# First gate/up pair of each token group in its own order, with the remainder's chain moved into pair 1 and x loaded ahead of weights

### Which function is being tuned?

```python
gate = lora_add(einsum('bnh,fh->bnf', x, W_gate), x, A_gate, B_gate)   # F = 2752, H = 1024, RANK = 16
up   = lora_add(einsum('bnh,fh->bnf', x, W_up), x, A_up, B_up)
act  = silu(gate) * up
down = lora_add(einsum('bnf,hf->bnh', act, W_down), act, A_down, B_down)
result = einsum('bsd,od->bso', down, base_w) + base_b + 2.0 * routed_lora(down)   # top 2 of 8 experts
return x + result
```

### What does the change do?

In words: ScalarE and VectorE get a routine `first_pair` each for pair 0, with an order of its own. The second half of the adapters' product gets its own tile (`phl2`, laid over half of `t_tmp`), so that both halves can be split ahead of `t_lora`. The remainder's silu, product and split, and the split of the down adapters, go from pair 0 into pair 1, and the matmul that uses the remainder into pair 2. On the load queue, x goes ahead of the weights at the start, pair 1's weights go ahead of the down adapters (`adn_units`), which take other raw buffers. In group 0 the splits of x come before those of the sums of x. A one-column silu is issued before the work starts and late in group 0. In the down projection two small steps come one product later.

```diff
-U_REM, U_AGU, U_ADN = 0, 1, 4
+U_REM, U_AGU, U_ADN = 0, 1, 6
...
 def gate_unit(i):
-    return 2 if i == 0 else 6 + 2 * (i - 1)
+    return 2 + 2 * i if i < 2 else 4 + 2 * i
...
+        t_tmp_at = place[0]
         t_tmp = sb("t_tmp", [P, 4, TOK], fp32)
+        phl2 = at("phl2", [P, 2, TOK], f32r, t_tmp_at + 2 * TOK * 4)
+        rem_act = [t_tmp[0:64, 2 + t] for t in range(2)]
...
             sp.dma_start(ids[:], idx).then_inc(idx_full, 16)
+            x_plains(0, 0)
             unit(0, U_REM, w_stream[W_REM])
-            x_plains(0, 0)
+            x_plains(0, 1)
             sp.wait_ge(id_step, 4)
             which[0] = adapters(0)
             agu_unit(0, which[0])
-            x_plains(0, 1)
-            gate_up(0, 0)
             x_plains(0, 2)
+            unit(0, gate_unit(0), w_stream[W_GU])
+            x_plains(0, 3)
             sp.dma_start(to_split_sb[:], to_split).then_inc(const_full, 16)
+            unit(0, up_unit(0), w_stream[W_GU + 1])
             sp.dma_start(kept_sb[:], kept).then_inc(const_full, 16)
             b_group(0, 0, which[0])
-            x_plains(0, 3)
             for s in range(SUPERS):
-                adn_units(s, which[s])
                 if s > 0:
                     sp.wait_ge(slab_used, s * OPS)
                     x_sum(T2)
                     x_sum(T4)
+                gate_up(s, 1)
+                if s > 0:
                     sp.wait_ge(slab_used, s * OPS + O_GU)
                     x_sum(T3)
-                gate_up(s, 1)
                 b_group(s, 1, which[s])
+                adn_units(s, which[s])
                 for i in range(2, FT):
                     gate_up(s, i)
                     if i % 2 == 1:
@@ -697,7 +703,7 @@
 
             def p_high(s, t):
                 ae.wait_ge(slab_used, s * OPS + O_AGU + t + 1)
-                rnd(phl[:, 0], ps_p[t][:]).then_inc(p_hi, 1)
+                rnd((phl2 if t else phl)[:, 0], ps_p[t][:]).then_inc(p_hi, 1)
 
...
                 if i >= 1:
-                    ae.wait_ge(pdn_done, s * ENTRIES + i + 1 if i > 1 else s * ENTRIES + 2)
+                    ae.wait_ge(pdn_done, s * ENTRIES + (i + 1 if i > 1 else 1))
                 else:
                     ae.wait_ge(t_ready[T3], HK * (s + 1))
                 src = Y[i % 2] if t else X[i % 2]
@@ -727,31 +733,69 @@
                 rnd(dn(t, 0, h), src).then_inc(dn_hi, 1)
 
             def rem_silu_part(t):
...
+            warm_silu()
+            x_plains(0, 0)
             hi(0)
             hi(1)
-            x_plains(0, 0)
             hi(2)
             hi(3)
             x_plains(0, 1)
-            for g in (T2, T1, T4):
-                x_sum(0, g, 0)
+            x_plains(0, 2)
             hi(4)
-            x_plains(0, 2)
-            for g in (T2, T1, T4):
-                x_sum(0, g, 1)
+            x_plains(0, 3)
             hi(5)
-            x_plains(0, 3)
-            x_sum(0, T2, 2)
-            x_sum(0, T2, 3)
-            x_sum(0, T1, 2)
-            x_sum(0, T1, 3)
...
+            for g in (T2, T1, T4):
+                for kk in range(HK):
+                    x_sum(0, g, kk)
+            p_high(0, 0)
+            p_high(0, 1)
...
+            def first_pair(s):
+                op = s * OPS + O_GU
+                n = FT * s
+                ae.wait_ge(slab_used, op + 1)
+                if s > 0:
+                    ae.wait_ge(stored[0], 16 * 2 * s * RES_USES[0])
+                else:
+                    ae.wait_ge(const_ready, 1)
+                rnd(X[0], ps_a[0][:]).then_inc(copied, 1)
+                for kk in range(HK):
+                    x_sum(s, T3, kk)
+                r_high(s, 0)
+                for j in range(4, 8):
+                    hi(op + j)
+                ae.wait_ge(slab_used, op + turn(0, S2) + 1)
+                rnd(Y[0], ps_a[0][:]).then_inc(copied, 1)
+                r_high(s, 1)
+                hi(op + 8)
+                ae.wait_ge(summed, 3 * n + 1)
+                ae.activation(X[0], X[0], ACT.Silu).then_inc(silu_done, 1)
+                hi(op + 9)
+                hi(op + 10)
+                ae.wait_ge(slab_used, op + turn(0, S3) + 1)
+                if s > 0:
+                    ae.wait_ge(stored[2], 16 * 2 * s * RES_USES[2])
+                rnd(Z, ps_a[0][:]).then_inc(copied, 1)
+                hi(op + 11)
+                ae.wait_ge(summed, 3 * n + 3)
+                ae.activation(Y[0], Y[0], ACT.Silu).then_inc(silu_done, 1)
...
+                    if i == 1:
+                        b_entry(s, 2)
+                        ae.wait_ge(rem_done, s + 1)
+                        rem_silu_part(0)
+                        rem_silu_part(1).then_inc(rem_silu, 1)
+                        act_high(s, 0, 0)
+                    act_high(s, i - 1, 1)
+                    if i == 1:
+                        adapters_down(s)
                     hi(op + 1)
...
+                    if i == 1:
+                        for t in range(2):
+                            ae.wait_ge(rem_gated, 2 * s + t + 1)
+                            rnd(phl[0:64, t], rem_act[t]).then_inc(rem_hi, 1)
...
+                    if i == FT - 1:
+                        op_high(s, 0)
+                        op_high(s, 1)
...
+                            if nxt and t == 1:
+                                warm_silu()
...
+                ve.wait_ge(rem_ready, 2 * s + 2)
...
+                q = phl2 if t else phl
+                low_part(q[:, 1], ps_p[t][:], q[:, 0]).then_inc(p_ready, 1)
...
+            x_sums_first(0)
             lo(0)
             lo(1)
-            x_sums_first(0)
             x_plains(0, 0)
             lo(2)
             lo(3)
             x_sums_first(1)
             x_plains(0, 1)
-            for g in (T2, T1, T4):
-                x_sum(0, g, 0)
-            lo(4)
             x_sums_first(2)
             x_plains(0, 2)
-            for g in (T2, T1, T4):
-                x_sum(0, g, 1)
-            lo(5)
-            calc_s1(0, 0)
+            lo(4)
             x_sums_first(3)
             x_plains(0, 3)
-            calc_s2(0, 0)
-            x_sum(0, T2, 2)
-            x_sum(0, T2, 3)
-            calc_s4(0, 0)
-            x_sum(0, T1, 2)
-            x_sum(0, T1, 3)
...
+            lo(5)
+            calc_s1(0, 0)
+            calc_s2(0, 0)
+            calc_s4(0, 0)
+            p_low(0, 0)
+            p_low(0, 1)
+            for kk in range(HK):
+                x_sum(0, T2, kk)
...
+            def first_pair(s):
+                op = s * OPS + O_GU
+                r_low(s, 0)
+                lo(op + 4)
+                calc_s3(s, 0)
+                for kk in range(HK):
+                    x_sum(s, T3, kk)
+                lo(op + 5)
+                add_gate(s, 0)
+                r_low(s, 1)
+                if s == 0:
+                    for kk in range(HK):
+                        x_sum(0, T4, kk)
+                lo(op + 6)
+                lo(op + 7)
+                calc_s1(s, 1)
+                add_fifth(s, 0)
+                lo(op + 8)
+                calc_s2(s, 1)
+                calc_s3(s, 1)
+                lo(op + 9)
+                lo(op + 10)
+                add_third(s, 0)
+                lo(op + 11)
+                calc_s4(s, 1)
...
-                calc_s3(s, 0)
...
+                if s > 0:
+                    p_low(s, 0)
+                    p_low(s, 1)
+                else:
+                    for kk in range(HK):
+                        x_sum(0, T1, kk)
+                first_pair(s)
...
+                    gate_tail(s, i - 1)
+                    lo(op)
+                    if i == 1:
+                        b_entry(s, 2)
+                        for t in range(2):
+                            ve.wait_ge(rem_silu, s + 1)
+                            ve.tensor_tensor(rem_act[t], rem_act[t], ps_rem[t][64:P, :], ALU.mult).then_inc(rem_gated, 1)
+                    act_low(s, i - 1, 0)
+                    if i > 1:
                         lo(op + 1)
-                    else:
-                        gate_tail(s, i - 1)
-                        lo(op)
-                        act_low(s, i - 1, 0)
+                    act_low(s, i - 1, 1)
+                    if i == 1:
+                        adapters_down(s)
                         lo(op + 1)
-                        act_low(s, i - 1, 1)
-                        if i % 2 == 0:
-                            sums_odd(s, i // 2 - 1)
+                    if i % 2 == 0:
...
+                    if i == 1:
+                        for t in range(2):
+                            ve.wait_ge(rem_hi, 2 * s + t + 1)
+                            low_part(phl[64:P, t], rem_act[t], phl[0:64, t]).then_inc(rem_ready, 1)
...
+                    q = phl2 if t else phl
                     for which in range(2):
-                        mm(ps_t[t][which][:], cgu[:, which], phl[:, 0], start=True)
-                        last = mm(ps_t[t][which][:], cgu[:, which], phl[:, 1], stop=True)
```

(179 more changed lines are left out.)

### What did one profiled run look like?

One profiled execution on the slowest core, in us unless ns is written; L12 is line 12 of the kernel. 1 busy time (PEld: TensorE's weight loads), 2 busy tenths in 40 slices (PEclk: granted clock), 3 DMA queues, 4 the chain that ended last, 5 costly groups with the idle time before them and its releaser, 6 DMA issues.

```text
span 1630.2 us, 19850 instructions
## 1 busy us (share of the span) xinstructions
PE 1595.7 (98%) x7004; PEld 1298.4 (80%) x7004; DVE 1051.6 (65%) x1725; ACT 685.7 (42%) x1210; POOL 144.3 (9%) x241
## 2 busy tenths in 40 slices
PE   5899999999999999999998999999999999999999
PEld 4688888888887888877886888888888788888777
DVE  8766666666668986554547666666666787555442
ACT  5534444434445454343335434444434454444321
POOL 0000000000000132001100000000000000000011
PEclk9999999999999999999999999999999999999999
DMA  5333333333357655545543333333333754335342
GB/s 195 104 104 108 101 108 103 105 110 104 111 195 245 205 188 178 174 158 179 193 144 105 109 106 105 107 110 110 111 110 110 245 181 149 109 118 168 97 162 84
DMA packets 92613, 224.39 MB, mean 138 GB/s; under 512 B 12578, under 2 KB 14754, under 8 KB 92514
## 3 DMA queue, kind: packets, MB, share of 16 engines
q1 hardware_dynamic: 74994, 165.69, 32.1%
q0 software_dynamic: 17520, 57.42, 9.6%
HBM read 173.78 MB, written 49.28 MB: 137 GB/s over the span
## 4 chain that ended last, share of the span: by engine, by line
PE 93%; DVE 4%; DMA 1%; issue 1%; ACT 0%; SPq 0%; DVEq 0%; ACTq 0%
PE bank L1429 93%; DVE xr L951 1%; DMA raw<-in_w_stream 1%; DVE w L951 1%; DMA x_tile<-in_x_t 0%; DVE phl L951 0%; PE bank L1662 0%; DVE r_mv L1100 0%; DVE adn L951 0%; DVE x_tile L1016 0%; DVE ev L1263 0%; DVE ev L1118 0%; DVE ev L1247 0%; DVE x_tile L1011 0%; ACT w L638 0%
## 5 line engine op out<-in xcount | busy, mean ns | idle before, releaser
L1429 PE MATMUL bank<-xr,w 128*128 128x512 f32 x6232 | 1461.5, 391 | 25.3 <-DVE xr L951 18.1
L1429 PEld LDWEIGHTS bank<-xr,w 128*128 128x128 f32 x6232 | 1172.4, 188 | 279.5 <-issue 20.3
L951 DVE TENSOR_TENSOR w<-raw,w 128x512 fp32r<-128x512 f32 (+1 forms) x266 | 180.8, 682 | 214.1 <-ACT w L638 213.8
L638 ACT ACTIVATE w<-raw 128x512 fp32r<-128x512 f32 (+1 forms) x266 | 164.3, 621 | 251.7 <-PE bank L1429 247.2
L951 DVE TENSOR_TENSOR w<-s_tmp,w 128x512 fp32r<-128x512 f32 x168 | 115.5, 688 | 192.1 <-ACT w L638 192.1
L638 ACT ACTIVATE ev<-bank 128x512 f32<-128x512 f32 x142 | 83.9, 597 | 256.7 <-PE bank L1429 256.6
L638 ACT ACTIVATE w<-s_tmp 128x512 fp32r<-128x512 f32 x168 | 104.9, 626 | 118.5 <-PE bank L1429 60.3
L951 DVE TENSOR_TENSOR xr<-x_tile,xr 128x512 fp32r<-128x512 f32 x216 | 152.0, 723 | 1.2 <-ACT xr L638 1.2
L638 ACT ACTIVATE xr<-x_tile 128x512 fp32r<-128x512 f32 x216 | 129.5, 617 | 8.6 <-DVE x_tile L1014 5.3
L951 DVE TENSOR_TENSOR w<-x_tile,w 128x512 fp32r<-128x512 f32 x100 | 73.8, 738 | 79.0 <-ACT w L638 78.0
L638 ACT ACTIVATE w<-x_tile 128x512 fp32r<-128x512 f32 x100 | 63.2, 632 | 142.8 <-PE bank L1429 142.8
(11 more groups left out here) (117 smaller groups left out, 896.7 us busy)
## 6 DMA issues: line engine op xcount, KB each, us to landing
raw<-in_w_stream SPq DMA_DIRECT2D x122, 512.0 KB, 3.8
x_tile<-op_d SPq DMA_DIRECT2D x140, 256.0 KB, 2.7
op_d<-t_tmp POOLq DMA_DIRECT2D x80, 256.0 KB, 3.0
op_d<-ev POOLq DMA_DIRECT2D x60, 256.0 KB, 2.3
x_tile<-in_w_stream SPq DMA_DIRECT2D x60, 256.0 KB, 3.9
raw<-in_w_stream SPq DMA_DIRECT2D x56, 256.0 KB, 3.7
b_raw<-in_b_gu SPq DMA_DIRECT2D x88, 128.0 KB, 2.6
x_tile<-in_x_t SPq DMA_DIRECT2D x32, 256.0 KB, 6.3
```

Of the source, the lines that this page charges most:

```text
L638: return ae.activation(dst, src, ACT.Copy)
L951: return ve.tensor_tensor(dst, src, high.bitcast(fp32), ALU.subtract)
L1429: return pe.matmul(ps, left, right, start=start, stop=stop, skip_group_check=True)
```

### How long did it take before?

| what | value |
|---|---|
| median of 3 runs | 1631.18 us (1630.32 to 1631.46) |
| the profiled execution | 1632.01 us, its span 1630.2 us |
| granted TensorE clock, mean | 0.998 |
| PE busy | 1595.7 us (98% of the span) |
| PEld busy | 1298.4 us (80%) |
| DVE busy | 1051.6 us (65%) |
| ACT busy | 685.7 us (42%) |
| POOL busy | 144.3 us (9%) |
| chain that ended last | PE 93%, DVE 4%, DMA 1%, issue 1% |

### What happened to the run time?

The kernel needs nearly the same time, 0.38% less.

The changed kernel takes 1625.64 us (median of 6 runs, 1623.87 to 1626.3) against 1631.32 us before in the same series. The ratio is 0.9962 with a 95% interval of 0.995 to 0.9974: 5.7 us less, where 14.5 us less had been forecast.

A forecast was written before the change was run, and what follows sets the result against it. TensorE bounds the whole span but starves at each group's start, about 16 us on the path; counting 9 us back in group 0 and 5.5 in group 1, 14.5 us in all, gave 1616.7 us, range 1609 to 1626 us.

The forecast's parts named there:

- the stop before A22: Group 0, pair 0: TensorE stands 1.50 us for a copy held up behind VectorE's chain, counted within 8.4 us of waits.
- about 1 us per group: Pair 1: new waits for pair 2's weights reusing raw buffers, and the moved chain before the first down-adapter product.
- 8.4 and 1.5 us: Group 0: 8.4 us of TensorE standing, and 1.5 us more for the 56 matmuls from 33.34 us.
- The stops of 1.74 us for the adapters' tile: Start of groups: TensorE loses 1.74 us in each; the own tile lets both adapter products be split early.
- The 9.9 and 6.1 us: Losses at group starts: group 0's 8.4 us standing plus 1.5 us slower matmuls; group 1's windows 6.1 us.
- VectorE nearly full: Pair 0 of group 0: VectorE stays nearly full, so not all 8.4 us come back.
- The 4.63 us: Group 1's chain: VectorE stands 4.63 us on pair 1's weight load, which no longer waits behind the down adapters.
- The strongest way to the other side: Pair 1, both groups: moved chain waits behind late load, old pair 0 gaps stay; 2 x 4.6 us more, 1640 us.
- TensorE run without a stop after the first pairs: After the group starts TensorE never stops, so all their losses, about 16 us, lie on the path.
- x's splits and TensorE's first products would come some 5 us sooner: Group start: putting off the sums of x brings x's splits and TensorE's first products some 5 us sooner.

### Why the prediction missed

The forecast was 1616.7 us, 9 us less in group 0 and 5.5 us less in group 1, with a range of 1609 to 1626 us. The measured 1625.64 us lies at the range's upper end, and the gain of 5.7 us is 0.39 of the 14.5 us forecast.

**The main cause.** The last two products of pair 0 are S3 and A22, and A22 can start only when ScalarE has copied S3's result out of their common PSUM bank into a buffer (Z). In the new order for pair 0 this copy stands behind two splits that need VectorE's weight sums of the next pair. In group 0 S3 ended at about 54 us, the sums came at 59.9 us, and so TensorE stood 7.32 us before A22, and 4.23 us in group 1. After the stops A22's 12 matmuls took 5.49 and 4.62 us in place of about 3. With the copy alone moved ahead of those two splits the kernel took 1613.16 us, 12.5 us less than as changed. With the copy left and the sums made sooner on VectorE it took 1616.06 us. Both ways end the same wait.

**The step that failed** is what the forecast made of TensorE's wait for this copy. It counted the stop before A22, 1.50 us in group 0 and 1.58 us in group 1 of the kernel before, among the waits to be won. For all new waits it took off "about 1 us per group", put into pair 1, for pair 2's weights in pair 1's buffers and for the moved remainder. In place of that the stop before A22 grew to 7.32 and 4.23 us, with about 4.1 us of slow matmuls behind. In pair 1 TensorE didn't stop; VectorE alone stood 1.04 and 0.90 us for pair 2's load. The forecast names VectorE's load and the transfers as what may hold the new order back, and has no term for a wait at the head of ScalarE's queue.

The Trainium skill, "TensorE: Matmul & The Clock Gate", section "Architectural detail: the array is 16× 32×32, not 1× 128×128", states that the queues of ScalarE and VectorE are strict FIFOs. The trace agrees: ScalarE was idle for 7.17 us with a ready copy in line behind two splits.

**What was right, and what was luck.** With the copy moved, the gain at the start of the groups comes near the forecast. One place, the down-adapter product of pair 2, comes after the same matmuls in every kernel. In group 0 it lies 10.9 us ahead of the kernel before (92.53 against 103.46 us), where 9 us was forecast. In group 1 it lies 18.7 us ahead (886.65 against 905.36 us), so 7.8 us more; less 1.35 us from the entry of the down projection this is 6.4 us, where 5.5 us was forecast. But the make-up in group 0 is another: 6.5 us less standing and 4.4 us less matmul time, where the forecast counted 8.4 and 1.5 us before its deduction. Of the 4.4 us, 1.6 us are 92 matmuls that took 21.14 us in this profile and 22.76 and 22.72 us in the two others with the same order up to there, so part of the match is luck. The stops of 1.74 us for the adapters' tile are gone but for 0.27 us in group 1; no run had the own tile alone.

**Sums and readings that were off.** The 9.9 and 6.1 us that the forecast counted, less about 1 us per group, are 14.0 us and not 14.5 us, and VectorE nearly full, which it names as a loss, has no term of its own. The 4.63 us that it took for VectorE's standing are the transfer's piece of the chain of waits: VectorE stood 1.59 us for this load of pair 1's weights in group 1 and 1.48 us in group 0, and in the changed kernel not at all.

**The strongest way to the other side**, a late load holding the moved chain in pair 1 of both groups (1640 us), did not come about: TensorE has no stop in pair 1 in either group of the changed kernel.

**A term left out.** The forecast had TensorE run without a stop after the first pairs. It stopped twice at the entry of each down projection, 0.81 and 0.54 us in group 0 and 0.82 and 0.54 us in group 1, and the diff moves the instructions that cause this. The kernel before with that part alone took 1627.1 us against 1631.95 us. So this gain was luck: without it the miss on the first pairs would have been larger still.

**A step that was half right** is that x's splits and TensorE's first products would come some 5 us sooner in group 0. The first matmul came no sooner (11.73 against 11.76 us), so loading x ahead of the weights bought nothing at that point. Ahead of the second step of the remainder's product TensorE now stood 1.81 us, where it had stood 0.83 us: the chain there runs through the adapters' load, which now is issued after two sets of x and lands at 13.1 us. But the later stops of 0.72 and 3.14 us for splits of x are gone, and the work up to A22 ended at 54.5 us in place of 62.2 us, 7.7 us sooner; 0.9 us of that is four matmuls that the change puts behind A22.

### What carries over to other kernels?

When the order on an engine is rewritten, go through each engine's queue, also the half-idle ones, and ask for every instruction whether one ahead of it waits for something later than its own inputs. Here the copy that frees a PSUM bank for TensorE belonged ahead of work prepared for the next pair. When a rewrite brings less than the stops that it removes, look for the longest new stop and for its releaser's idle time before reordering anything else: here moving two lines behind a copy brought 12.5 us, twice the 5.7 us of the whole rewrite.

### What did the runs show of the hardware?

Two stops before A22, the last product of pair 0, cost more than their idle time. After TensorE stood 7.32 us in group 0 the granted clock was 0.63 in the window from 60 to 70 us, and after 4.23 us in group 1 it was 0.83 in the window from 860 to 870 us; the 12 matmuls behind took 5.49 and 4.62 us against 3.00 and 3.01 us behind the stops of 2.38 and 0.46 us with the copy moved, where the clock was 1.00. That is the level of 2.4 GHz; the windows under 1.00 are partly at 1.2 GHz. With the sums made sooner, stops of 0.60 and 2.68 us came close together, and the 12 matmuls took 4.36 us. It isn't the length of one stop alone: in the kernel before, 2.06 us of standing in pair 1 were followed by 12 matmuls in 4.61 us in group 0 and in 3.02 us in group 1. With the entry of the down projection changed alone, 2.04 us at the same places were followed by 4.61 and 4.62 us. So what followed nearly the same stop differed by 1.6 us between two profiles.

The Trainium skill, "TensorE: Matmul & The Clock Gate", section "What's actually happening", has the clock at half or at full rate and nothing between. The trace agrees as far as it goes: a mean of 0.63 over 10 us can be made of the two levels, and A22's 5.49 us are close to twice 2.88 us.

The 92 matmuls from 18.60 us took 22.76 us in the profile of the changed kernel, with a granted clock of 0.93 from 20 to 40 us, and 21.14 us in that with the copy moved, with a clock of 1.00. The order up to there is the same, and the cause stays open.
